# A decoder layer on eight cores: narrow filler matmuls ahead of the first scores, and a new written order of every engine's steps

## The chip, the cores and the metric

The kernel runs on the eight cores of one Trainium2 chip. Each core has five engines with an instruction stream of its own: TensorE (PE in the profile, its weight loads PEld), VectorE (DVE), ScalarE (ACT), GpSimd (POOL) and SyncE (SP), which issues the DMAs here. The cores do not talk to each other. The metric is device time in microseconds, and the time of a run is that of the slowest core.

## The reference

There are 32 items of 128 tokens with 128 features; each core takes four of them, called items 0 to 3 below. What is computed, cut to what matters:

```python
def reference(x, ctx, gamma, beta, W_qkv, W_out, w_gate, w_up, w_down):
    # self attention, 16 heads of 8, causal, window 32, on a layer norm of a layer norm
    x = x + attn(layernorm(x))          # attn(u) = softmax(q k^T) v W_out^T + u
    # cross attention, 16 heads of 8; keys and values are ctx itself
    x = x + xattn(layernorm(x), ctx, ctx)
    # feed forward with ternary weights and activations rounded to 8 bits
    u = layernorm(x)
    h = square(relu(bitlinear(u, w_gate))) * bitlinear(u, w_up)
    return x + bitlinear(h, w_down)

def bitlinear(x, w):
    scale = 127 / max(abs(x), axis=-1)
    return (round(x * scale) / scale) @ ternary(w).T
```

## The kernel before

Everything is written by hand, with one instruction stream for each engine and semaphores between them. The work of one item is cut into named steps. `ORDER_TEXT` lists them all in one line of text; a word such as `s1.0.2@4523` is step `s1`, part 0, item 2, and the digits after the @ are the PSUM banks that it writes. Each engine walks the text and issues those steps that are its own, in that order. So the text fixes, for each engine, what stands behind what; a step that has to wait holds up all later steps of its engine. The same text decides which earlier step must have emptied a bank before it is written again (`occupants`, `is_free`).

The steps that matter below, in the order in which an item goes through them:

- **Opening.** VectorE takes the statistics of x (`sstats`, L864), ScalarE the root (`spow`), VectorE normalises (`z`, L872), TensorE transposes (`zT`, L711), ScalarE takes that (`xn`, L468). Part 0 is item 0 alone and part 1 the other three together, whose x is loaded by a DMA of its own. TensorE then projects queries and keys (`qp`, `k0`, `kp`, L720) and values (`v`, L730). For item 0 VectorE spreads the keys over four slots (`sk1`, L878); for the others GpSimd does so (`sk2`, L369).
- **Self attention.** `s1` computes scores with tokens as rows (mask first, L589, then queries by keys, L602); VectorE takes their maxima in two halves (`smax`, L886). `s2` computes the scores again with keys as rows (L613, L619). TensorE turns the negative maxima (`snT`, L647), ScalarE takes them (`sntake`), TensorE adds them to `s2` (`sneg`, L658) and ScalarE takes the exponential in two halves (`sexp`, L508). `spv` is the product with the values (L681), `stake` its copy, `sOT` its turn (L694), `snorm` the division (L897, L899), `sOn` (L744) and `sonT` another turn, `sP` the output projection (L751), `x1` the residual (L909).
- **Cross attention.** The same with c in front: `xstats`, `xpow`, `xq` (L918) normalise, `cT` turns, `c1` and `c2` are the scores (L629, L638), `cmax`, `cnT`, `cneg`, `cexp`, `cpv`, `ctake`, `cOT`, `cnorm`. GpSimd spreads the context keys in four copies (`ck1`, L375, of the load `c_kT`) and the context values once (`cv`, L380).
- **Feed forward.** `x2` or, for the last item, `lx2`; `fstats` (L856, L858), `centre`, `fmax` (L947), `inv` (L952), `fac` (L958), `shift` or `lshift`; `xqT` turns (L765), `xqtake` takes; `gate` and `up` (L772, L780); `relu` (L539), `square` (L544), `gated` (L971), `hmax` (L976), `hinv`, `hfac`, `hshift`; `hT` (L791), `htake` (L557), `dn` (L800), `y` (L999), `store`.
- **Weights.** `wsum`, `wcross`, `wmean` and nine `wround` steps on GpSimd make the ternary weights.

`warm` is a filler: a matmul of zeros (L703) whose result nobody reads, put where TensorE would else stand idle. SyncE issues the loads once at the start: x of item 0, the first weights, x of the others, the second weights, the context transposed (`c_kT`), the context. The first lines of the stream that builds the scores read:

```python
pe.wait_ge(emptied["qp"], GROUP_OF[g] + 1)
if g == 0:
    pe.wait_ge(emptied["k0"], 1)
else:
    pe.wait_ge(s_k_alone, g)
```

## Time and profile before

| | us |
|---|---|
| median of 3 runs | 67.94 (67.87 to 68.05) |
| the profiled execution, whole | 67.47 |
| its slowest core, first to last instruction | 65.7 |
| its fastest core | 64.4 |
| PE busy on the slowest core | 55.7 (85%) |
| DVE busy | 44.0 (67%) |
| ACT busy | 40.7 (62%) |
| POOL busy | 34.2 (52%) |

The span is from a core's first instruction to its last; 1.8 us of the execution lie around it. Busy shares are means over the whole span; TensorE's contains fillers, and a single engine may be the limit in one stage and wait in the next. In the rows further down a line such as "6.45 0.69 DVE L878" is an instruction of VectorE from source line 878 that starts 6.45 us after the core's first instruction and lasts 0.69 us.

### The profile page before, as it was taken

What the parts mean: (1) busy time and instruction counts of PE and PEld (TensorE: products, weight loads), DVE (VectorE), ACT (ScalarE), POOL (GpSimd) and SP (SyncE); (2) the same over time, 40 slices, a digit from 0 to 9 for tenths busy, and PEclk for the clock granted to TensorE, in tenths of its full rate; (3) what the DMA queues carried; (4) which work ended last, traced back from release to release, by engine and by line L of the source; (5) the groups of instructions that cost most, each with busy time, mean ns of one, the idle gap of its engine ahead of it and who ended that gap; (6) DMA issues with size and microseconds to landing.
All of it is one profiled execution on the core that took longest, in us unless ns stands there. A gap on an engine that the chain in (4) does not pass through costs nothing.

```text
span 65.7 us, 2593 instructions; the slowest of 8 cores (64.4 to 65.7 us)
## 1 busy us (share of the span) xinstructions
PE 55.7 (85%) x1054; PEld 34.0 (52%) x1054; DVE 44.0 (67%) x125; ACT 40.7 (62%) x79; POOL 34.2 (52%) x96
## 2 busy tenths in 40 slices
PE   2988997899998989989989998988997797694930
PEld 1315565377676748763754763662672453223710
DVE  4640859675572008774984987975989858999450
ACT  5782212697228790359249429429698999689910
POOL 5572189889998881404004006562527674775300
PEclk9999999999999999999999999999999999999999
DMA  0699991000000000000000000000000000000022
...
DMA packets 1451, 2.25 MB, mean 34 GB/s; under 512 B 160, under 2 KB 1056, under 8 KB 1440
## 3 DMA queue, kind: packets, MB, share of 16 engines
...
q8 instruction: 8, 0.13, 0.8%
...
HBM read 1.84 MB, written 0.26 MB: 32 GB/s over the span
## 4 chain that ended last, share of the span: by engine, by line
PE 51%; DVE 22%; ACT 10%; issue 9%; DMA 3%; DVEq 0%; ACTq 0%
DVE c_neg L886 7%; PE psum L629 7%; PE psum L638 5%; PE psum L619 5%; PE psum L602 5%; PE psum L681 5%; PE psum L720 4%; PE psum L694 4%; ACT hidden L552 4%; DMA x_in<-in_x 3%; PE psum L791 3%; DVE hidden L971 2%; PE psum L589 2%; ACT xnT L468 2%; DVE z L872 2%
## 5 line engine op out<-in xcount | busy, mean ns | idle before, releaser
L886 DVE TENSOR_REDUCE c_neg<-psum 128x8 bf16<-128x1024 f32 x8 | 9.5, 1220 | 2.0 <-PE psum L629 2.0
L886 DVE TENSOR_REDUCE s_neg<-psum 128x8 bf16<-128x512 f32 x8 | 5.3, 684 | 7.0 <-PE psum L602 7.0
L508 ACT ACTIVATE s_exp<-psum 128x1024 f32<-128x1024 f32 x8 | 8.0, 1027 | 0.7 <-PE psum L658 0.6
L508 ACT ACTIVATE c_exp<-psum 128x1024 f32<-128x1024 f32 x8 | 7.8, 1021 | 0.7 <-PE psum L658 0.5
L703 PE MATMUL psum<-zeros 128*128 128x512 bf16 x19 | 7.0, 485 | 1.2 <-DVE zeros L816 1.2
L629 PE MATMUL psum<-c_k,c_q 32*128 32x512 f32 x32 | 4.6, 636 | 1.1 <-DVE x L909 0.8
L339 POOL TENSOR_SCALAR c_var<-c_mv 128x1 f32<-128x1 f32 x4 | 0.8, 191 | 8.8 <-DVE c_mv L858 8.8
L681 PE MATMUL psum<-c_exp,c_v 128*32 128x128 f32 x128 | 4.8, 277 | 0.5 <-ACT c_exp L508 0.5
L638 PE MATMUL psum<-c_q,c_k 32*128 32x128 f32 x128 | 4.7, 283 | 0.2
L619 PE MATMUL psum<-s_q,s_k 32*128 32x128 f32 x128 | 4.7, 283 | 0.0
L638 PEld LDWEIGHTS psum<-c_q,c_k 32*128 32x128 f32 x128 | 3.9, 186 | 1.3 <-DVE c_neg L886 1.3
L619 PEld LDWEIGHTS psum<-s_q,s_k 32*128 32x128 f32 x128 | 3.9, 186 | 1.0 <-issue 1.0
L681 PEld LDWEIGHTS psum<-c_exp,c_v 128*32 128x32 f32 x128 | 3.0, 109 | 2.7 <-ACT c_exp L508 1.5
L681 PE MATMUL psum<-s_exp,s_v 128*32 128x128 f32 x128 | 4.4, 276 | 0.0
L602 PE MATMUL psum<-s_k,s_q 32*32 32x256 f32 x128 | 4.1, 444 | 0.0
L703 PEld LDWEIGHTS psum<-zeros 128*128 128x128 bf16 x19 | 2.2, 121 | 3.1 <-DVE zeros L816 1.2
L681 PEld LDWEIGHTS psum<-s_exp,s_v 128*32 128x32 f32 x128 | 3.2, 109 | 0.9 <-issue 0.4
L422 POOL TENSOR_TENSOR x<-c_o,x 128x128 f32<-128x128 f32 x3 | 1.4, 455 | 4.3 <-DVE c_o L899 4.2
L791 PE MATMUL psum<-ident,hidden 128*128 128x128 f32 x16 | 2.5, 279 | 1.3 <-ACT hidden L552 1.0
L500 ACT CAST c_negT<-psum 128x128 bf16<-128x128 f32 x4 | 1.1, 266 | 3.9 <-PE psum L647 3.9
L369 POOL TENSOR_TENSOR s_k<-s_k,of_slot 128x512 f32<-128x512 f32 x3 | 3.1, 1041 | 0.5 <-ACT s_k L479 0.5
L515 ACT COPY s_oT<-psum 128x256 f32<-128x256 f32 x4 | 1.5, 377 | 3.0 <-PE psum L681 3.0
...
## 6 DMA issues: line engine op xcount, KB each, us to landing
...
c_kT<-in_ctx_t SPq DMA_DIRECT2D x1, 256.0 KB, 7.6
c_kn<-in_ctx_k SPq DMA_DIRECT2D x1, 256.0 KB, 7.8
...
```

What stands on the lines that cost most here:

```text
L369: G.tensor_tensor(s_k1[:, g], s_k[:, token(g)].unsqueeze(1).to_broadcast([128, HPC, S]), of_slot[:].unsqueeze(2).to_broadcast([128, HPC, S ...
L508: nc.scalar.activation(exp[:, g % EXPS, 2 * half:2 * half + 2, :], two_banks(scores, g, half), ACT.Exp, scale=SCALE).then_inc(emptied[scor ...
L552: nc.scalar.activation(hidden[:, g, :], hidden[:, g, :], ACT.Identity, bias=plus_round[:, 0:1], scale=h_small[:, g, 3:4]).then_inc(h_shift ...
L602: last = mm(bank("s1", g, i)[by_head(c, BLOCK), 0:HPC * SEEN], s_q[rows, queries], s_k1[rows, g, :, first:first + SEEN], start=False, stop ...
L619: mm(bank("s2", g, i)[:, by_head(j, S)], s_k1[rows, g, j, :], s_q[rows, token(g)], start=False, stop=False, skip_group_check=True)
L629: last = mm(bank("c1", g, i), c_q[rows, g, :], c_k1[rows, :, token(g)], start=True, stop=True, skip_group_check=True)
L638: mm(bank("c2", g, i)[:, by_head(j, S)], c_k1[rows, j, token(g)], c_q[rows, g, :], start=(j == 0), stop=False, skip_group_check=True)
L681: last = mm(to[VC * two:VC * (two + 1), by_head(i, S)], v[:, g].rearrange("p h c -> p (h c)")[:, first:first + VC], exp[:, g % EXPS, 2 * i ...
L694: last = tr(bank(name, g)[:, by_head(two, S)], oT[:, g, by_head(two, S)], ident[:])
L703: mm(bank("warm", i), zeros[:, 0:128], zeros[:], start=True, stop=True, skip_group_check=True)
L791: last = tr(bank("hT", g)[:, at], hidden[:, g, at], ident[:])
L886: V.tensor_reduce(neg[:, g, 2 * half:2 * half + 2, 0:HPC], two_banks(name, g, half)[:, :, 0:HPC * width] .rearrange("p i (j k) -> p i j k" ...
```

## The change

The step `warm` gets a second width: with item 1 in its word it streams 128 columns, with item 0 512 as before. `ORDER_TEXT` is replaced by another order of the same steps, with other banks. Before there were 19 wide fillers, eight of them ahead of the first `s1`; now there are six wide and 21 narrow ones ahead of it, one narrow one right behind it, and ten wide ones from the last item's cross attention on. Nothing else in the code differs: no other step is added, removed or changed in itself. The order of the four engines differs in many places; the lines below hold those that the text comes to, "..." stands for the others.

```diff
 ORDER_TEXT = """
-const.0.0 warm.0.0@7 negs.0.0 fill.0.0 warm.1.0@7 slots.0.0 warm.2.0@7 sfill.0.0 const.1.0 warm.3.0@7 sstats.0.0
-warm.4.0@7 slots.1.0 spow.0.0 sbase.0.0 warm.5.0@7 cfill.0.0 z.0.0 sbase.1.0 seen.0.0@0 zT.0.0@1 seentake.0.0
-sbase.2.0 warm.6.0@7 xn.0.0 k0.0.0@1 qp.0.0@0 sk1.0.0 warm.7.0@7 qtake.0.0 sstats.0.1 s1.0.0@6701 spow.0.1 sbase.0.1
-s2.0.0@2345 smax.0.0 z.0.1 sbase.1.1 smax.1.0 zT.0.1@6 sbase.2.1 snT.0.0@7 xn.0.1 v.0.0@0 wsum.0.0 vtake.0.0 kp.0.1@6
-sntake.0.0 ck1.0.0 cv.0.0 sneg.0.0 ktake.0.1 wcross.0.0@7 sexp.0.0 sk2.0.1 qp.0.1@0 wmean.0.0 v.0.1@1 qtake.0.1
-ck1.1.0 sexp.1.0 s1.0.1@2367 sk2.0.2 vtake.0.1 spv.0.0@0 smax.0.1 ck1.2.0 spv.1.0 sk2.0.3 smax.1.1 s1.0.2@4523
-stake.0.0 s2.0.1@0167 wround.0.0 smax.0.2 wround.1.0 smax.1.2 ck1.3.0 snT.0.1@4 sOT.0.0@5 sntake.0.1 snT.0.2@2
-snorm.0.0 sntake.0.2 wround.2.0 sneg.0.1 sexp.0.1 s2.0.2@2345 wround.3.0 wround.4.0 sexp.1.1 sOn.0.0@0 wround.5.0
-sneg.0.2 spv.0.1@1 sexp.0.2 wround.6.0 spv.1.1 sonT.0.0 wround.7.0 stake.0.1 s1.0.3@6723 sexp.1.2 wround.8.0 sOT.0.1@1
-sP.0.0@0 smax.0.3 spv.0.2@4 snorm.0.1 spv.1.2 x1.0.0 sOn.0.1@5 xstats.0.0 stake.0.2 s2.0.3@6701 sonT.0.1 smax.1.3
-xpow.0.0 xq.0.0 sOT.0.2@2 snT.0.3@3 sP.0.1@5 snorm.0.2 sntake.0.3 cT.0.0@4 x1.0.1 sneg.0.3 cqtake.0.0 xstats.0.1
...
-cOT.0.0@1 cnT.0.1@0 cT.0.2@4 cnorm.0.0 sP.0.3@5 cntake.0.1 cqtake.0.2 x1.0.3 cneg.0.1 x2.0.0 xstats.0.3 cexp.0.1
-c1.0.2@0145 fstats.0.0 xpow.0.3 centre.0.0 cexp.1.1 cpv.0.1@2 cmax.0.2 fpow.0.0 cpv.1.1 fmax.0.0 cmax.1.2 c2.0.2@6701
...
-cpv.1.2 cmax.1.3 gate.0.0@6 ctake.0.2 c2.0.3@0145 relu.0.0 square.0.0 fmax.0.1 cnT.0.3@2 cOT.0.2@3 inv.0.1 fprod.0.1
-cntake.0.3 fac.0.1 up.0.0@6 cnorm.0.2 shift.0.1 cneg.0.3 gated.0.0 cexp.0.3 xqT.0.1@3 warm.8.0@7 warm.9.0@7 hmax.0.0
-x2.0.2 cexp.1.3 cpv.0.3@2 hinv.0.0 yscale.0.0 hfac.0.0 fstats.0.2 hshift.0.0 cpv.1.3 centre.0.2 fpow.0.2 fmax.0.2
-xqtake.0.1 inv.0.2 hT.0.0@4 ctake.0.3 fac.0.2 fprod.0.2 shift.0.2 cOT.0.3@5 gate.0.1@2 htake.0.0 cnorm.0.3 xqT.0.2@3
-up.0.1@0 relu.0.1 lx2.0.3 dn.0.0@1 xqtake.0.2 centre.0.3 square.0.1 fmax.0.3 gate.0.2@3 fstats.0.3 up.0.2@2 relu.0.2
-warm.10.0@7 inv.0.3 fpow.0.3 fac.0.3 warm.11.0@7 lshift.0.3 square.0.2 gated.0.1 xqT.0.3@3 fprod.0.3 warm.12.0@7
-xqtake.0.3 hmax.0.1 gate.0.3@3 up.0.3@0 gated.0.2 relu.0.3 warm.13.0@7 warm.14.0@7 hinv.0.1 warm.15.0@7 yscale.0.1
-hmax.0.2 square.0.3 warm.16.0@7 warm.17.0@7 hfac.0.1 warm.18.0@7 yscale.0.2 hinv.0.2 gated.0.3 hshift.0.1 hfac.0.2
-hmax.0.3 hshift.0.2 hT.0.1@0 hinv.0.3 yscale.0.3 htake.0.1 hfac.0.3 hT.0.2@3 hshift.0.3 y.0.0 htake.0.2 hT.0.3@0
-store.0.0 dn.0.1@1 htake.0.3 dn.0.2@3 y.0.1 y.0.2 store.0.1 dn.0.3@0 store.0.2 y.0.3 store.0.3
...
+fill.0.0 warm.0.0@7 negs.0.0 const.0.0 warm.1.0@7 warm.2.0@7 sfill.0.0 const.1.0 slots.0.0 warm.3.0@7 sstats.0.0
+cfill.0.0 warm.4.0@7 slots.1.0 sbase.0.0 warm.5.0@7 spow.0.0 warm.6.1@7 warm.7.1@7 warm.8.1@7 sbase.1.0 z.0.0
+seen.0.0@0 warm.9.1@7 sbase.2.0 seentake.0.0 warm.10.1@7 zT.0.0@1 warm.11.1@7 xn.0.0 warm.12.1@7 warm.13.1@7
+warm.14.1@7 warm.15.1@7 warm.16.1@7 qp.0.0@1 sstats.0.1 k0.0.0@0 qtake.0.0 warm.17.1@7 warm.18.1@7 warm.19.1@7
+warm.20.1@7 sk1.0.0 warm.21.1@7 spow.0.1 sbase.0.1 warm.22.1@7 warm.23.1@7 warm.24.1@7 warm.25.1@7 z.0.1 warm.26.1@7
+s1.0.0@6701 sbase.1.1 warm.27.1@5 zT.0.1@2 smax.0.0 sbase.2.1 xn.0.1 smax.1.0 s2.0.0@4567 wsum.0.0 ck1.0.0 snT.0.0@0
+kp.0.1@1 sntake.0.0 ck1.1.0 qp.0.1@0 ktake.0.1 cv.0.0 sneg.0.0 qtake.0.1 wcross.0.0@1 sk2.0.1 sexp.0.0 v.0.0@2
+wmean.0.0 v.0.1@3 sk2.0.2 vtake.0.0 sexp.1.0 s1.0.1@4501 wround.0.0 spv.0.0@2 vtake.0.1 smax.0.1 wround.1.0 spv.1.0
+smax.1.1 s1.0.2@6745 wround.2.0 stake.0.0 wround.3.0 s2.0.1@2301 smax.0.2 wround.4.0 smax.1.2 wround.5.0 snT.0.1@6
+sOT.0.0@7 sntake.0.1 snT.0.2@4 snorm.0.0 wround.6.0 sntake.0.2 sneg.0.1 sexp.0.1 s2.0.2@4567 sk2.0.3 sexp.1.1 ck1.2.0
+sneg.0.2 wround.7.0 spv.0.1@2 sexp.0.2 spv.1.1 wround.8.0 sOn.0.0@3 stake.0.1 s1.0.3@0145 ck1.3.0 sonT.0.0 sexp.1.2
+sOT.0.1@3 spv.0.2@2 smax.0.3 sP.0.0@6 snorm.0.1 spv.1.2 x1.0.0 sOn.0.1@3 stake.0.2 xstats.0.0 s2.0.3@0167 sonT.0.1
+smax.1.3 xpow.0.0 xq.0.0 sOT.0.2@4 snT.0.3@5 sP.0.1@3 snorm.0.2 sntake.0.3 cT.0.0@2 x1.0.1 sneg.0.3 cqtake.0.0
+xstats.0.1 sexp.0.3 c1.0.0@4523 xpow.0.1 sexp.1.3 sOn.0.2@0 cmax.0.0 spv.0.3@1 sonT.0.2 spv.1.3 xq.0.1 cmax.1.0
...
+cexp.0.1 c1.0.2@6723 fstats.0.0 xpow.0.3 centre.0.0 cexp.1.1 cpv.0.1@4 fmax.0.0 fpow.0.0 cmax.0.2 fprod.0.0 cpv.1.1
+inv.0.0 cmax.1.2 c2.0.2@0167 ctake.0.1 fac.0.0 cOT.0.1@4 xq.0.3 cnT.0.2@5 shift.0.0 cnorm.0.1 cT.0.3@2 cntake.0.2
...
+square.0.0 xqT.0.1@0 cnT.0.3@1 cOT.0.2@2 cntake.0.3 up.0.0@3 xqtake.0.1 cnorm.0.2 cneg.0.3 gated.0.0 up.0.1@0 cexp.0.3
+x2.0.2 gate.0.1@1 warm.28.0@2 fstats.0.2 relu.0.1 centre.0.2 cpv.0.3@6 fpow.0.2 fmax.0.2 cexp.1.3 warm.29.0@7 inv.0.2
+hmax.0.0 fprod.0.2 square.0.1 hinv.0.0 cpv.1.3 fac.0.2 hfac.0.0 shift.0.2 gated.0.1 ctake.0.3 xqT.0.2@4 hshift.0.0
+yscale.0.0 hmax.0.1 cOT.0.3@5 xqtake.0.2 cnorm.0.3 yscale.0.1 hT.0.0@0 lx2.0.3 gate.0.2@1 htake.0.0 up.0.2@5
+centre.0.3 fmax.0.3 relu.0.2 inv.0.3 dn.0.0@4 fac.0.3 lshift.0.3 square.0.2 y.0.0 xqT.0.3@1 fstats.0.3 warm.30.0@7
+store.0.0 xqtake.0.3 gated.0.2 fpow.0.3 gate.0.3@1 up.0.3@0 hmax.0.2 relu.0.3 warm.31.0@7 fprod.0.3 warm.32.0@7
+warm.33.0@7 hinv.0.1 square.0.3 warm.34.0@7 hfac.0.1 hinv.0.2 warm.35.0@7 hfac.0.2 hshift.0.1 warm.36.0@7 gated.0.3
+yscale.0.2 hshift.0.2 hmax.0.3 hT.0.1@1 htake.0.1 hinv.0.3 yscale.0.3 hT.0.2@0 hfac.0.3 hshift.0.3 dn.0.1@1 htake.0.2
+hT.0.3@5 y.0.1 dn.0.2@4 store.0.1 htake.0.3 warm.37.0@7 y.0.2 store.0.2 dn.0.3@5 y.0.3 store.0.3
 """
...
             def warm(g, i):
 
+                columns = 128 if g else 512
                 is_free(pe, "warm", i)
                 if i == 0:
                     pe.wait_ge(zeros_set, 1)
-                mm(bank("warm", i), zeros[:, 0:128], zeros[:], start=True, stop=True, skip_group_check=True)
+                mm(bank("warm", i)[:, 0:columns], zeros[:, 0:128], zeros[:, 0:columns], start=True, stop=True,
+                   skip_group_check=True)
 
             def z_turn(p, i):
                 is_free(pe, "zT", p)
```

Step by step, in the order of each engine:

- TensorE, opening: five narrow fillers around `seen`, six between `zT.0.0` and the projections, ten between `k0` and `s1.0.0`; `qp.0.0` ahead of `k0.0.0`; `zT.0.1` directly behind `s1.0.0`, ahead of `s2.0.0`; `kp` and `qp` of the other items ahead of `sneg.0.0`, both `v` steps behind it.
- VectorE, opening: `sstats.0.1` ahead of `sk1.0.0`, `z.0.1` ahead of `smax.0.0`. ScalarE: `cfill` ahead of `spow`. GpSimd: `fill` ahead of `const`; `ck1.1.0` ahead of `cv.0.0` and `sk2.0.1`; seven `wround` steps ahead of `sk2.0.3`.
- Middle: `sneg.0.2` and `spv` of item 1 ahead of `sOn.0.0`; `xq.0.1` and `xq.0.2` between the two halves of `cmax` of the item before; `xqT.0.0` and its take ahead of `cneg.0.2` and `cexp.0.2`; `fmax.0.1` and `inv.0.1` ahead of `cmax.0.3`.
- Tail: `xqT.0.1` ahead of `cnT.0.3`; `gate` and `up` of item 1 ahead of `cpv.0.3`; `relu.0.1` between `cexp.0.3` and `cexp.1.3`, `square.0.1` and `shift.0.2` ahead of `ctake.0.3`; `gated.0.1` and `hmax.0.1` ahead of `cnorm.0.3`; `fstats.0.3` behind `lshift.0.3`; `y.0.0` directly behind it; `dn.0.1` ahead of `hT.0.3`.

## Rows read from the trace of the kernel before

**Rows 1.** Span and mean granted TensorE clock of two of the eight cores

```profile
core 3: 65.7 us, clock 1.000
...
core 7: 65.1 us, clock 1.000
```

**Rows 2.** Granted TensorE clock in 40 slices, the slowest core (page, part 2)

```profile
PEclk9999999999999999999999999999999999999999
```

**Rows 3.** Timeline, core 3, opening: start us, us, engine, line, operation, out<-in, count, idle before

```profile
1.18 2.74 PE L703 MATMUL psum<-zeros 128*128 128x512 bf16 x6 [1.18 <-DVE zeros L816]
...
2.56 0.43 SPq L305 DMA_DIRECT2D c_kT<-in_ctx_t  x1
...
6.45 0.69 DVE L878 TENSOR_TENSOR s_k<-psum,of_slot 128x512 f32<-128x512 f32 x1 [2.13 <-PE psum L720]
...
7.06 0.67 DVE L864 BATCH_NORM_STATS2 s_bn<-x_in 128x6 f32<-128x128 f32 x3
...
7.39 1.40 PE L602 MATMUL psum<-s_k,s_q 32*32 32x256 f32 x32
...
9.51 0.85 DVE L872 TENSOR_SCALAR z<-x_in,s_mv,s_rstd 128x128 f32<-128x128 f32 x3
...
10.27 0.69 DVE L886 TENSOR_REDUCE s_neg<-psum 128x8 bf16<-128x512 f32 x1
...
14.89 0.90 PE L602 MATMUL psum<-s_k,s_q 32*32 32x256 f32 x32
```

**Rows 4.** Timeline, core 4, opening

```profile
5.89 0.69 DVE L878 TENSOR_TENSOR s_k<-psum,of_slot 128x512 f32<-128x512 f32 x1 [1.67 <-PE psum L720]
...
6.82 0.80 PE L602 MATMUL psum<-s_k,s_q 32*32 32x256 f32 x29
...
13.77 0.91 PE L602 MATMUL psum<-s_k,s_q 32*32 32x256 f32 x32
```

**Rows 5.** Timeline, core 7, around the second item's keys

```profile
11.68 0.69 POOL L375 TENSOR_SCALAR c_k<-c_kT,of_slot 128x512 f32<-128x512 f32 x1
...
12.35 0.63 POOL L380 TENSOR_SCALAR c_v<-c_kn 128x512 f32<-128x512 f32 x1
...
12.94 1.04 POOL L369 TENSOR_TENSOR s_k<-s_k,of_slot 128x512 f32<-128x512 f32 x1
...
14.44 0.91 PE L602 MATMUL psum<-s_k,s_q 32*32 32x256 f32 x32
```

**Rows 6.** DMA issues of core 7: KB each, us from issue to landing

```profile
c_kT<-in_ctx_t SPq DMA_DIRECT2D x1, 256.0 KB, 8.8
```

**Rows 7.** Chain that ended last, core 3, middle: start us, us, what

```profile
21.74 0.26 PE psum L744
...
22.39 1.03 ACT s_exp L508
...
23.56 0.33 PE psum L589 x16
```

**Rows 8.** Timeline, core 3, tail

```profile
49.78 1.94 ACT L508 ACTIVATE c_exp<-psum 128x1024 f32<-128x1024 f32 x2 [0.18 <-PE psum L658]
...
53.53 0.26 DVE L897 RECIPROCAL c_rs<-psum 128x16 f32<-128x16 f32 x1 [0.54 <-PE psum L694]
...
54.00 0.58 ACT L539 ACTIVATE hidden<-psum 128x512 f32<-128x512 f32 x1
...
54.81 0.29 DVE L947 TENSOR_REDUCE f_small<-xc 128x1 f32<-128x128 f32 x1
...
55.43 0.13 DVE L952 RECIPROCAL f_small<-f_small 128x1 f32<-128x1 f32 x1
...
57.50 1.46 PE L703 MATMUL psum<-zeros 128*128 128x512 bf16 x6
...
58.82 0.69 DVE L971 TENSOR_TENSOR hidden<-hidden,psum 128x512 f32<-128x512 f32 x1
...
62.84 0.38 PE L800 MATMUL psum<-wq,hT 128*128 128x128 bf16 x4 [0.33 <-ACT hT L557]
```

10 lines of the change are left out of this document (5 added, 5 removed).

## The prediction

> **What bounds the kernel now.** I read the spans of all cores first, because the time is that of the slowest of eight. Core 3 is the slowest with 65.7 us and core 7 has 65.1 [rows 1]. Then I looked for the place where the cores part, by laying the timelines of several cores beside each other. They part in the opening, and nowhere later: the product of queries and keys of the second item (L602, second time) starts at 14.89 on core 3 and at 14.44 on core 7 [rows 3, 5]. From there to the end is 65.7 - 14.89 = 50.8 us on the one core and 65.1 - 14.44 = 50.7 on the other. So whatever the opening gives or takes until that product comes through to the end one for one, and the rest can be treated as a body of its own.
>
> Why is core 3 late? The page's clock row reads full speed in every slice [rows 2], but the durations say that it is not so from the start. The six wide fillers at the start take 2.74 us, the six in the tail 1.46 [rows 3, 8]; allowing for the tail of the last one that is about 0.43 and 0.22 us each, or 512 columns at 1.2 and at 2.4 GHz. The first product of queries and keys then takes 1.40 us on core 3 and 0.80 on core 4 [rows 3, 4]. So core 3 still runs its first scores at 1.2 GHz and core 4 runs them at 2.4. Before that both engines had done the same: six fillers in a row, then single pieces with gaps. With so little work between 4 and 7 us it was left to chance which core rose in time. All told core 3's second product comes 14.89 - 13.77 = 1.12 us after core 4's [rows 3, 4]; 0.6 of it is the slow first product itself, and the 0.56 by which the masked keys (L878) start later, 6.45 against 5.89, are partly the clock's and partly the loads'. I price a late clock at 0.6 to 1.1 us.
>
> **The fillers.** The wide ones ahead of the first scores were eight; now six wide and 21 narrow ones stand there, in the gaps where TensorE waits. No row shows a 128x128 filler. The nearest is the down projection, which also loads a 128x128 bf16 weight for each 128 columns: four take 0.38 us and, with some 0.22 for the last one to drain, that is 55 ns from one to the next at 2.4 GHz [rows 8]; at half the clock I estimate 110. The ten between the key projection and the first scores cost 0.55 to 1.1 us. They stand beside the masked keys, which take 0.69 us [rows 3] after some 0.3 for the projection to come out. At 2.4 GHz they are hidden whole; at 1.2 GHz the excess is 0.1. The six between the transpose and the projections cost 0.33 to 0.66 and stand beside ScalarE's take of about half a microsecond and the waits around it; the five around the mask copy cost 0.55 and delay only that copy, which nothing awaits until 7 us. I take zero for all of them, with 0 to 0.2 as bounds. What they buy: TensorE has work all through the stretch in which core 3 had gaps, so I expect every core to be at 2.4 GHz when the first scores begin. That is 0.6 to 1.1 us on a core such as core 3, and nothing on core 7 or 4.
>
> **The opening's new order.** VectorE now does the statistics of the three other items before the masked keys, not behind them, and their normalisation before the first maxima. The statistics took 0.67 us at 7.06 and the normalisation 0.85 us at 9.51, between the two halves of the maxima; the second half ended at 10.96 [rows 3]. VectorE had been idle 2.13 us ahead of the masked keys [rows 3], so the statistics are hidden there if the other items' x has landed. The query projection now goes ahead of the key projection, which puts the masked keys back by a projection (0.15 to 0.3), and ScalarE's second fill goes ahead of the root, which I put at 0.1 because the fill fits almost whole into ScalarE's wait for the first statistics. In sum the masked keys come 0 to 0.4 later and the second half of the maxima 0.85 earlier: a gain of 0.3 to 0.8 for a core that has the clock.
>
> **A wait that takes its place.** GpSimd now does two of the context key copies (L375) and the context values (L380) before the second item's masked keys (L369); it was one copy. Each copy holds GpSimd for 12.35 - 11.68 = 0.67, the values for 0.59, the masked keys for 1.04 [rows 5]. On core 7 the context keys are issued at 2.56 and need 8.8 us to land [rows 3, 6], so they land at 11.36; 11.36 + 0.67 + 0.67 + 0.59 + 1.04 and 0.1 for the hand-over is 14.4, where the product starts at 14.44 today [rows 5]. So on core 7 the opening gains nothing: TensorE comes earlier and waits for GpSimd, and behind the waiting product stand all of TensorE's later steps. Core 3 gains 1.1 to 1.4.
>
> **The body.** In the middle the second sum of maxima of item 2 is put ahead of the turn of item 0's output (L744). That turn takes 0.26 us on the chain, the exponential follows right behind at 22.39, and the fourth item's scores wait for it at 23.56 [rows 7]: a gain of 0.26 (0.1 to 0.35). Two normalisations of the cross-attention's queries now stand between the halves of the maxima; by a third of the 0.85 us row [rows 3] each takes 0.28, most of it beside TensorE's other work, and I take a loss of 0.1 (0 to 0.3).
>
> In the tail the second item's feed-forward comes sooner. The last item's two exponentials ran back to back from 49.78 for 1.94 us; now that item's relu, 0.58 us [rows 8], stands between them, and its transpose ahead of the last maxima's turn: 0.55 + 0.1 later. From the end of the exponentials, 51.72, to the last normalisation, 53.53, were 1.81 us. Now a square (0.55 until it hands on), a gating and a maximum (0.69 each, by the gating's row [rows 8]) stand ahead of it on VectorE: 1.95, so 0.14 more. Against that the last item's statistics leave the chain: its largest value ended at 55.10 and the reciprocal began at 55.43 [rows 8], where it could have begun at 55.12: 0.31 back. The gating of the last item, at 58.82 [rows 8], waits for its own square, not for VectorE, so the two operations that left VectorE's tail give nothing by themselves. One down projection now goes ahead of the last transposes: 0.05. The tail is 0.65 + 0.14 - 0.31 + 0.05 = 0.53 longer, bounds 0 and 0.9. The body as a whole is -0.26 + 0.1 + 0.53, a loss of about 0.35, bounds -0.3 and +0.9.
>
> **The sum.** Core 7 comes to 65.1 + 0 + 0.35 = 65.5, core 3 to 65.7 - 1.25 + 0.35 = 64.8. The slowest is 65.5, 0.2 less than today, so the profiled execution's 67.47 becomes 67.3. The median of the runs shown is 67.94, higher by 0.47. If that has nothing to do with what is changed, the median becomes 67.8. But there is a reading that explains it: a core whose loads are as late as core 7's and whose clock is as late as core 3's would span 65.1 + 0.6 to 1.1, 65.7 to 66.2, and with the 1.8 us around the span give 67.5 to 68.0. Such a core would drop to 65.5 as well, and the median to 67.3. I take the middle, 67.55, which is 0.4 us or 0.6% faster.
>
> **Rivals.** *The tail costs nothing.* If relu fits while ScalarE would wait for TensorE anyway, or the last item is bound by VectorE's load more than I read, the body gains 0.1 to 0.3 and the time is about 67.0. For it speaks that a gating and a maximum leave VectorE's last stretch; against it, that the two exponentials ran without a gap.
> *No change.* The late clock stays on some core, or another core's wait takes its place exactly: 67.9. Within 0.3%, 0.2 us, this kernel cannot be told from the one before. Core 4 had its clock without narrow fillers, so part of what core 3 loses is luck. The Trainium skill, "TensorE: Matmul & The Clock Gate", Part 1, says the same of the chip: how many matmuls run at the low clock differs between runs of one kernel, and the ramp costs under 1% of a typical span. The two cores here agree with the first half; 1.12 us on 65.7 is more than the second half says, and by that half, an estimate of at most 0.66, the gain would stay below 0.7 even without the losses.
> *Slower: GpSimd's order.* The second product starts 3.05 us after the context keys land, where it was 2.4. Once they land later than 11.9 on some core, its 15.0 passes the start that core 3 has today; with the body's 0.35 a landing at 12.2 gives 15.25 + 50.75 + 0.35 = 66.35 and 68.2 to 68.5. On core 7 they land at 11.36, so it wants 0.5 to 0.8 us more.
>
> **How the numbers follow.** My forecast, 67.55 within 67.2 to 67.8: 0.35. Tail for nothing, about 67.0: 0.18. No change, 67.75 to 68.15: 0.22. Slower by GpSimd's order or by the body's upper bound, 68.15 to 68.7: 0.25. Faster by over 0.3% is then 0.53, the same 0.22, slower 0.25. The range goes from 66.9 to 68.3, which leaves out about one in ten on either side.
>
> **What would show it.** Right: the first product of queries and keys takes about 0.8 us on every core; no idle time ahead of the transposes of the other items; the second product starts at 14.5 or less on the slowest core, and there GpSimd's masked keys end it; in the tail a relu between the last two exponentials and no statistics ahead of the last reciprocal. From the second product to the end would be 51.1, not 50.75. Wrong: some core's first product still takes 1.4; narrow fillers that go on after the masked keys are ready; a stretch from the second product to the end under 50.7 or over 51.6, which would put the mistake in the body.

## The result and the profile after

The changed kernel is slower: 69.12 us (median of 68.68, 68.83, 69.42 and 69.57) against 68.0 for the kernel before on the same chip, a ratio of 1.018 (95% interval 1.013 to 1.023). The forecast was 67.55 within 66.9 to 68.3. Ratios, here and below, leave out executions in which one die fell back or which took over 1.5% more than the fastest of their kernel; one late core is enough for that, so the ratios flatter the fastest kernels below, which lose two of six executions (h1), three of seven (c1) and three of six (g3).

Spans of four of the eight cores, changed kernel, its profiled execution (68.68 us):

```profile
core 1: 65.6 us, clock 1.000
...
core 3: 66.0 us, clock 1.000
...
core 5: 66.8 us, clock 1.000
...
core 7: 66.9 us, clock 1.000
```

Core 3, the slowest before with 65.7 [rows 1], is now 66.0, and core 7 has gone from 65.1 to 66.9. The opening is not where it went. Core 3's opening (timeline: start, length, engine, line, operation; the lines of the changed kernel stand 2 to 4 further down than before):

```profile
1.18 3.06 PE L706 MATMUL psum<-zeros 128*128 128x512 bf16 x9 [1.18 <-DVE zeros L820]
...
5.18 0.50 PE L706 MATMUL psum<-zeros 128*128 128x128 bf16 x6
...
6.52 0.72 PE L706 MATMUL psum<-zeros 128*128 128x128 bf16 x10
...
6.80 0.69 DVE L882 TENSOR_TENSOR s_k<-psum,of_slot 128x512 f32<-128x512 f32 x1 [0.48 <-PE psum L724]
...
7.73 0.85 PE L604 MATMUL psum<-s_k,s_q 32*32 32x256 f32 x32
...
8.69 1.29 DVE L890 TENSOR_REDUCE s_neg<-psum 128x8 bf16<-128x512 f32 x2 [0.43 <-PE psum L604]
...
14.21 0.89 PE L604 MATMUL psum<-s_k,s_q 32*32 32x256 f32 x32
...
15.14 1.29 DVE L890 TENSOR_REDUCE s_neg<-psum 128x8 bf16<-128x512 f32 x2 [0.58 <-PE psum L604]
```

The first product takes 0.85 where it took 1.40 [rows 3]: core 3 now has 2.4 GHz by its first scores, and so have all eight (0.84 to 0.86). The two halves of the first maxima follow each other without the normalisation between them. The second product starts at 14.21, not 14.89.

Core 7, from the context keys to the last sum:

```profile
10.03 1.35 POOL L377 TENSOR_SCALAR c_k<-c_kT,of_slot 128x512 f32<-128x512 f32 x2
...
12.24 2.04 POOL L371 TENSOR_TENSOR s_k<-s_k,of_slot 128x512 f32<-128x512 f32 x2 [0.25 <-ACT s_k L481]
...
13.94 0.89 PE L604 MATMUL psum<-s_k,s_q 32*32 32x256 f32 x32
...
14.87 1.29 DVE L890 TENSOR_REDUCE s_neg<-psum 128x8 bf16<-128x512 f32 x2 [0.58 <-PE psum L604]
...
63.31 0.35 DVE L1003 SCALAR_TENSOR_TENSOR y_out<-psum,h_small,x 128x128 f32<-128x128 f32 x1 [0.65 <-PE psum L804]
```

The second product starts 0.5 earlier than in [rows 5]. But from it to the end are 66.9 - 13.94 = 53.0 us, where the prediction said 51.1. Two stretches make that up. I cut the span at two rows that every core has: the third row of maxima (L890, the second item's first) and the last sum (L1003). Between them lie 63.31 + 0.35 - 14.87 = 48.79 us on core 7. Before, this stretch took 47.76 to 47.86 on all cores (mean 47.82); now 48.72 to 49.09 (mean 48.87). I call it the body. Before, it is so much the same on all cores that the mean over the eight cores of another kernel shows a change of 0.1 to 0.2. Behind the last sum come the stores: 1.94 to 1.97 on every core before, now 1.97 to 2.01 on four cores, 2.56 on core 5 and 3.18 to 3.25 on cores 0, 6 and 7.

The transfers of core 7 from 62 to 67 us, and SyncE's wait for the last of them:

```profile
DMA  0000002851006720004067200000010000000000
...
q1 hardware_dynamic: 432, 0.20, 14.1%
q8 instruction: 1, 0.02, 1.1%
...
out<-y_out SPq DMA_DIRECT2D x3, 64.0 KB, 2.3
```

```profile
SPq L130 <- DMA out<-y_out: 2.5, 1, 2.5
```

and of core 1 from 62 to 66 us:

```profile
DMA  0000000387200058610000005862000000000000
...
q1 hardware_dynamic: 432, 0.20, 16.8%
...
out<-y_out SPq DMA_DIRECT2D x3, 64.0 KB, 1.6
```

```profile
SPq L130 <- DMA out<-y_out: 1.3, 1, 1.3
```

Core 7 has one packet more, of kind instruction, 16 KB long. Most of its store packets come to an end as on core 1, at 64.90, and then a lone digit stands about 1 us behind: 18 packets, one after another, from 65.18 to 65.93. The piece runs from 64.28 for 0.90 us, so it ends as the first of them starts. I read that as packets queued behind the piece on one DMA engine; the trace does not name the engine of a packet. Queue q8 brought eight such pieces on every core before, the last at 48.4 to 49.6 us; they come about every 256 of TensorE's instructions (on core 7 now when 240, 494, 745, 1053, 1265, 1520, 1746 and 2063 of them have started, 260 apart in the mean), so I take them for its code. In the changed kernel six cores fetched a ninth, at 63.0 to 64.3 us. On cores 2 and 3 it was through by 64.1, ahead of the last store, whose time stayed at 2.00 and 1.97; on the four others it lay amid the last store. Without it the slowest core would have been core 5, by an estimate of 15.21 to its third row of maxima, 49.01 of body and 1.97 of stores: 66.2 us, not 66.9. The Trainium skill, "Runtime: NRT & Kernel Launch", Instruction fetch mechanics, says that an engine's instruction memory is refilled in blocks of 16 KiB, 256 instructions, over a DMA queue of its own, and that the cost is mostly hidden. Size and pitch agree with the trace. "Mostly hidden" does not hold where nothing comes after: 0.6 to 1.3 us on those four cores.

The tail on core 7, for [rows 8]:

```profile
49.52 1.02 ACT L510 ACTIVATE c_exp<-psum 128x1024 f32<-128x1024 f32 x1 [0.30 <-PE psum L660]
...
50.44 0.59 ACT L541 ACTIVATE hidden<-psum 128x512 f32<-128x512 f32 x1
...
50.92 1.03 ACT L510 ACTIVATE c_exp<-psum 128x1024 f32<-128x1024 f32 x1
...
52.49 0.69 DVE L975 TENSOR_TENSOR hidden<-hidden,psum 128x512 f32<-128x512 f32 x1
...
53.22 0.69 DVE L980 TENSOR_REDUCE h_small<-hidden 128x1 f32<-128x512 f32 x1
...
53.82 0.25 DVE L901 RECIPROCAL c_rs<-psum 128x16 f32<-128x16 f32 x1
...
55.11 0.29 DVE L951 TENSOR_REDUCE f_small<-xc 128x1 f32<-128x128 f32 x1
...
55.43 0.17 DVE L956 RECIPROCAL f_small<-f_small 128x1 f32<-128x1 f32 x1
```

The relu stands between the last two exponentials, the gating and the maximum of the second item end as the last normalisation (53.82) begins, and the reciprocal follows the largest value with no statistics between. That is what was foreseen, and at nearly the foreseen prices. The row at 49.52, the first half of the last item's exponential, cuts the body into a middle and a tail. Before, on core 3, that half starts at 49.78 [rows 8] and the third row of maxima is

```profile
15.83 1.29 DVE L886 TENSOR_REDUCE s_neg<-psum 128x8 bf16<-128x512 f32 x2 [0.69 <-PE psum L602]
```

From the one to the other were 49.78 - 15.83 = 33.95 us; on core 7 now they are 49.52 - 14.87 = 34.65. Over all eight cores the means are 33.91 and 34.72. So 0.81 of the body's 1.05 is lost in the middle, before the tail begins. By the same means the last exponential is 0.48 later behind the relu, the last normalisation 0.07 more behind the gating and the maximum, and the reciprocal gets 0.30 back: the tail loses 0.24.

### The profile page after: what moved, and what is told of

It reads as the page before. It is cut to its first block, busy times and chain, and to the rows that moved or that the text cites. A ratio compares the mean times of both kernels' runs of the same rounds, so it can differ in the third digit from the quotient of the medians.

```text
span 66.9 us, 2629 instructions; the slowest of 8 cores (65.6 to 66.9 us)
## 1 busy us (share of the span) xinstructions
PE 55.7 (83%) x1073; PEld 34.7 (52%) x1073; DVE 44.5 (66%) x125; ACT 40.8 (61%) x79; POOL 34.4 (51%) x96
## 4 chain that ended last, share of the span: by engine, by line
PE 62%; DVE 17%; ACT 10%; issue 5%; DVEq 0%
PE psum L683 8%; PE psum L640 7%; PE psum L621 7%; PE psum L706 6%; PE psum L631 5%; PE psum L604 4%; DVE c_neg L890 4%; PE psum L696 4%; PE psum L724 3%; PE psum L615 2%; ACT c_exp L510 2%; ACT hT L559 2%; PE psum L591 2%; ACT hidden L541 2%; ACT hidden L546 2%
## 5 line engine op out<-in xcount | busy, mean ns | idle before, releaser
L890 DVE TENSOR_REDUCE c_neg<-psum 128x8 bf16<-128x1024 f32 x8 | 9.7, 1218 | 1.9 <-PE psum L631 1.8
L706 PE MATMUL psum<-zeros 128*128 128x128 bf16 (+1 forms) x38 | 8.2, 353 | 1.2 <-DVE zeros L820 1.2
L890 DVE TENSOR_REDUCE s_neg<-psum 128x8 bf16<-128x512 f32 x8 | 5.2, 683 | 6.0 <-PE psum L604 6.0
L706 PEld LDWEIGHTS psum<-zeros 128*128 128x128 bf16 x38 | 3.8, 118 | 4.4 <-issue 2.5
L502 ACT CAST s_negT<-psum 128x128 bf16<-128x128 f32 x4 | 1.1, 265 | 5.1 <-PE psum L649 5.1
L604 PE MATMUL psum<-s_k,s_q 32*32 32x256 f32 x128 | 3.5, 384 | 0.0
L559 ACT ACTIVATE hT<-psum,minus_round 128x512 bf16<-128x512 f32 x4 | 2.7, 687 | 1.0 <-PE psum L795 0.9
```

Source lines behind the costliest of these rows:

```text
L559: nc.scalar.activation(hT[:, g].rearrange("p c n -> p (c n)"), bank("hT", g), ACT.Identity, bias=minus_round[:, 0:1]).then_inc(emptied["hT ...
L604: last = mm(bank("s1", g, i)[by_head(c, BLOCK), 0:HPC * SEEN], s_q[rows, queries], s_k1[rows, g, :, first:first + SEEN], start=False, stop ...
L706: mm(bank("warm", i)[:, 0:columns], zeros[:, 0:128], zeros[:, 0:columns], start=True, stop=True, skip_group_check=True)
L890: V.tensor_reduce(neg[:, g, 2 * half:2 * half + 2, 0:HPC], two_banks(name, g, half)[:, :, 0:HPC * width] .rearrange("p i (j k) -> p i j k" ...
```

## The experiments

Eighteen kernels ran. The body is the mean over eight cores; "stores" is the time from the last sum to the end; a ratio is against the kernel before on the same chip, and kernels without one were executed once.

| kernel | body | stores | ratio (95%) |
|---|---|---|---|
| before | 47.82 | 1.94-1.97 | 1 |
| changed | 48.87 | 1.97-3.25 | 1.018 (1.013-1.023) |
| a1, no narrow fillers | 48.93 | 1.94-1.98 | 1.035 (1.030-1.040) |
| a2, same columns joined | 48.89 | 1.94-2.02 | 1.012 (1.007-1.017) |
| b1, before with more code | 47.85 | 1.94-1.97, one 3.72 | 1.006 (1.003-1.009) |
| h1, new opening, old body | 47.82 | 1.95-2.01 | 0.988 (0.983-0.993) |
| c1, h1 + early maxima | 47.66 | 1.95-2.04 | 0.986 (0.982-0.989) |
| c2, h1 + three steps between | 48.55 | 1.95-1.98 | |
| c3, a2 with none between | 49.04 | 1.94-1.98 | 1.013 (1.007-1.019) |
| c4, a2 with relu behind | 49.14 | 1.94-2.04 | |
| e1, a2 with tail undone | 52.05 | 1.94-1.97 | |
| e2, e1 + none between | 51.81 | 1.94-2.04 | |
| e3, c1 + late statistics | 47.72 | 1.95-2.06 | 0.999 (0.995-1.002) |
| e4, changed, 14 fillers | 48.91 | 1.94-1.99 | 1.011 (1.007-1.016) |
| g1, h1 + norms between | 48.06 | 1.94-1.99 | |
| g2, a2, last item first | 51.92 | 1.94-1.99 | |
| g3, e3 with 8 fillers | 47.68 | 1.94-2.01 | 0.988 (0.983-0.994) |
| g4, e4 with more code | 48.81 | 1.94-1.98 | 1.010 (1.005-1.016) |
| k1, changed again | 48.96 | 1.97-3.51 | 1.020 (1.014-1.025) |
| k2, changed, one filler more | 48.94 | 1.94-3.58 | 1.015 (1.008-1.021) |

**The fillers and the code.** a1 leaves the narrow fillers out, a2 joins them, b1 cuts the wide tail fillers of the kernel before, h1 puts the new opening (with a2's fillers) ahead of the old body.

```diff
# a1: every warm.N.1 taken out
-zT.0.0@1 warm.11.1@7 xn.0.0 warm.12.1@7 warm.13.1@7
+zT.0.0@1 xn.0.0
# a2: the second number of a filler becomes its width in 128 columns
-                columns = 128 if g else 512
+                columns = 128 * g if g else 512
-warm.6.1@7 warm.7.1@7 warm.8.1@7 sbase.1.0
+warm.6.3@7 sbase.1.0
# b1, in the order of before; each of warm.13 to warm.18 so
-warm.13.0@7
+warm.13.1@7 warm.14.1@7 warm.15.1@7 warm.16.1@7
# h1: a2's order up to s1.0.1 on TensorE (wmean, vtake.0.1, sbase.2.1 on the others), then before's, banks two further
-s1.0.1@2367 spv.0.0@0
+s1.0.1@4501 spv.0.0@2
```

> The changed kernel without its 22 narrow fillers; all other steps stay in the new order. The code theory: TensorE then has 2203 instructions instead of 2247, its code is fetched in 8 pieces of 16 KB and not 9, nothing queues ahead of the last stores, and the stores land some 2.0 us after the last sum on every core (they take up to 3.2 in the changed kernel). Without a late clock that is 69.1 - 1.2 = 67.9; where a core keeps the low clock up to its first scores, 0.6 to 1.1 more on it, so 67.8 to 68.7 in all. The order theory: the time went into the body's new order alone, the fillers have nothing to do with it, and the time stays at 69.1 or rises to 69.7 with the late clock.

> The changed kernel with its 22 narrow fillers joined into 8 of 128 to 512 columns each, the same columns in the same gaps; 14 fillers fewer, 28 TensorE instructions fewer, 2219 in all. The code theory: 8 pieces of code, no ninth among the last stores, every core at 2.4 GHz by its first scores as in the changed kernel, the stores land 2.0 us after the last sum: 69.1 - 1.2 = 67.9, bounds 67.7 and 68.3, that is about as fast as the kernel before, since the body's order eats the opening's gain. The order theory: 69.0 to 69.3, no change against the changed kernel, as TensorE does the same work in the same places.

> The kernel before with its six wide tail fillers cut into 24 of 128 columns: the same columns in the same place, nothing else changed, 36 TensorE instructions more, 2247 as in the changed kernel. The code theory: a ninth piece of code is fetched at 61 to 64 us, beside the last stores, on most cores, and the time rises from 68.0 by 0.8 to 1.2, to 68.8 to 69.2. If instead the order of the steps is all that counts, the time stays at 67.9 to 68.1.

> The changed kernel's opening (all engines up to the second item's first product, the narrow fillers joined into 8 of the same columns) in front of the body of the kernel before, about 2221 TensorE instructions. If the opening is worth 0.6 us on the slowest core, as the two traces show by the third row of maxima, and the body of before costs 47.85 us from there, then 68.0 - 0.6 = 67.4, bounds 67.1 and 67.6. If the opening's gain belongs to the body's order (its waits only move along), 67.9 to 68.1. By the code theory 8 pieces of code; with a ninth it would be 68.4.

a1 was the slowest of the four, at 70.3, and missed its range: no ninth piece, but the new order without its fillers is late on every core. The first and the second product of core 2:

```profile
8.33 1.40 PE L602 MATMUL psum<-s_k,s_q 32*32 32x256 f32 x32
...
16.61 0.89 PE L602 MATMUL psum<-s_k,s_q 32*32 32x256 f32 x32
```

All eight cores are like this one or nearly so; the third row of maxima starts at 15.7 to 17.5, with the fillers at 14.7 to 15.2. The fillers do what they are for, and the new order needs them more than the old one did. a2 has no ninth piece and its stores land in 2.0 on all cores, but its time fell by 0.6% and not by the 1.7% expected: in four of six executions one core reached 67 us. What made it late there is not in a trace. Two causes that would do it are. One is seen on core 7 of the profiled execution:

```profile
11.64 1.36 POOL L376 TENSOR_SCALAR c_k<-c_kT,of_slot 128x512 f32<-128x512 f32 x2 [1.66 <-DMA c_kT<-in_ctx_t]
...
13.56 2.04 POOL L370 TENSOR_TENSOR s_k<-s_k,of_slot 128x512 f32<-128x512 f32 x2
...
14.75 0.73 PE L603 MATMUL psum<-s_k,s_q 32*32 32x256 f32 x32 [0.35 <-POOL s_k L370]
```

This is the wait that the prediction named: keys that land at 11.6 hold the second product until 14.75. In the changed kernel's profile they landed by 10.0 there. That core spans 66.3, so this alone was not enough. The other is the clock: in c4 below, with the same opening, two cores still take 1.40 and 1.39 for their first product and come to the third row of maxima at 16.3 and 16.2, which with 48.9 and 2.0 makes 67.2. Over all profiles the first product is that slow on 4 of 16 cores with the old opening (before, b1), on 9 of 112 with joined fillers and on none of 24 with the narrow ones (changed, k1, k2).

b1 rose by 0.6%, 0.4 us, less than expected. Its profile has the ninth piece on three cores: on core 0 at 63.3 us, where the stores take 3.72, and on cores 1 and 4 only after the last sum's store. SyncE's wait on core 0 and on core 5:

```profile
SPq L130 <- DMA out<-y_out: 3.0, 1, 3.0
```

```profile
SPq L130 <- DMA out<-y_out: 1.2, 1, 1.2
```

h1 came out a little better than expected: 0.988 of 67.83 is 67.0, and the median of all six executions is 67.22. The opening by itself is worth 0.6 to 0.8 us, and the body, 47.82, is that of before to the hundredth. So the changed kernel loses this gain and 1.1 us more behind the second product.

**The body, part by part.** c1, c2 and g1 add one part each to h1; c3 and c4 take one out of a2.

```diff
# c1
-sOn.0.0@2 sneg.0.2
+sneg.0.2 sOn.0.0@2
# c2
-sP.0.0@2 spv.0.2@6 spv.1.2
+spv.0.2@6 sP.0.0@2 spv.1.2
-sOn.0.3@2 cpv.0.0@3 cpv.1.0
+cpv.0.0@3 sOn.0.3@2 cpv.1.0
-cpv.0.2@1 cpv.1.2 gate.0.0@0
+cpv.0.2@1 gate.0.0@0 cpv.1.2
# c3: c2's three moves the other way, in a2
# c4
-cexp.0.3 relu.0.1 cexp.1.3
+cexp.0.3 cexp.1.3 relu.0.1
# g1
-cmax.0.0 cmax.1.0 xq.0.1
+cmax.0.0 xq.0.1 cmax.1.0
-cmax.0.1 cmax.1.1 xq.0.2
+cmax.0.1 xq.0.2 cmax.1.1
```

> The opening alone (the run h1), plus one step of the changed kernel's middle: the second sum of maxima of item 2 ahead of the turn of item 0's output. In the run h1 the stretch from the third row of maxima to the last sum is 47.77 to 47.88 us on all cores, so an effect of 0.1 is seen on every core. If the 0.37 us that this step gains at item 2's exponentials carries through, the stretch becomes 47.45 (47.4 to 47.6) and the time 66.8. If the next step waits for something else (VectorE's maxima or the turn of item 0's output, now later), it stays at 47.7 to 47.85 and the time at 67.1 to 67.3.

> The opening alone (the run h1), plus the three places where the changed order puts a full-array step of TensorE between the two halves of a tiled product: the out projection of item 0 between the halves of item 2's product, the turn of item 3's output between those of item 0's cross product, the gate of item 0 between those of item 2's. Nothing else moves. If the place itself costs (weights of a full-array step and of a tiled one cannot be loaded while the other runs), each second half comes 0.3 to 0.5 later than in h1 and the stretch from the third row of maxima to the last sum grows from 47.8 by 0.5 to 1.1, to 48.3 to 48.9. If the second half waited for the exponentials anyway, it stays within 0.1 of 47.8.

> The opening alone (h1), plus the normalisations of items 1 and 2 between the halves of the cross maxima, as in the changed order. The prediction's term is a loss of 0.1 (0 to 0.3) each on the way to the next scores. If they sit on the chain, the stretch from the third row of maxima to the last sum goes from 47.8 to 47.9 to 48.3; if TensorE's work hides them, it stays within 0.05.

> The changed kernel with joined fillers (the run a2), with these three steps taken out from between the halves again: two ahead of the first half, the gate behind the second. If they are what the body lost by, the stretch from the third row of maxima to the last sum falls from 48.7 to 49.1 to about 48.0 (47.8 to 48.3), and the time from 68.8 to 68.0. If the loss lies with the normalisations between the maxima and with the tail's order, it stays above 48.5 and the time at 68.5 to 68.8.

> The run a2, with the second item's relu behind the last exponential and no longer between the last two. By the prediction's term the relu costs 0.55 there: the last exponential ends 0.45 to 0.55 earlier than in a2 and the stretch to the last sum falls from 48.7 to 49.1 to 48.2 to 48.6. If VectorE sets the pace behind the exponentials (the square, gating and maximum of the second item, which then come later), it falls by less than 0.2.

c2 is the find: +0.73, of which the first place makes 0.3, the second nothing and the third 0.4. The first place, TensorE in h1 (core 4), where the out projection (L754) stands ahead of the two halves of item 2's product (L682):

```profile
24.32 0.39 PE L754 MATMUL psum<-w,s_onT 128*128 128x128 f32 x2
24.63 1.08 PE L682 MATMUL psum<-s_exp,s_v 128*32 128x128 f32 x32
25.65 0.33 PE L747 MATMUL psum<-ident,s_o 128*128 128x128 f32 x1
```

and in c2 (core 0), where it stands between them:

```profile
24.22 0.64 PE L682 MATMUL psum<-s_exp,s_v 128*32 128x128 f32 x16
24.79 0.49 PE L754 MATMUL psum<-w,s_onT 128*128 128x128 f32 x2
25.21 0.65 PE L682 MATMUL psum<-s_exp,s_v 128*32 128x128 f32 x16
25.79 0.33 PE L747 MATMUL psum<-ident,s_o 128*128 128x128 f32 x1
```

The same three steps take 25.65 - 24.32 = 1.33 us together and 25.79 - 24.22 = 1.57 with the projection in the middle: 0.24 more, with no wait shown. At the second place the same kind of step costs nothing, as the second half waited for the exponential in h1 anyway. At the third place the gate waits for ScalarE's xqT, with the second half queued behind it, and the last exponentials come another 0.4 later; that is mostly a wait. The Trainium skill, "TensorEngine Tiling (Array Packing)", Key Properties, says that a change of the tiling mode drains TensorE; two changes more for 0.24 us agree with it, though no row shows the drain itself.

c1's 0.39 at item 2's exponentials shrinks to 0.16 at the end, with cores from 47.33 to 47.93. g1 costs 0.24 for two normalisations.

Taking parts out gives little back. c3 leaves the body at 49.04: the second halves come 0.15, 0.30 and 0.44 earlier than in a2, but at the third place ScalarE's relu (L540) now waits for the later gate with item 2's take behind it (0.34 later than in a2), and the last exponentials come 0.16 later. c4 shows the same in the tail: the last exponential comes 0.45 earlier, near the price of the relu, but the square of the second item comes 0.18 later, VectorE's gating waits for it, and the last normalisation behind them comes 0.17 later. Two cores were slower still (49.28 and 49.66), with the low clock from 55.5 and 57.3 us on.

**The tail.** e1 and e2 put more of the old tail into a2, g2 takes only the queues apart that c4 pointed at. All three keep a2's banks.

```diff
# e1
-cexp.0.3 relu.0.1 cexp.1.3 square.0.1 shift.0.2 ctake.0.3
+cexp.0.3 cexp.1.3 shift.0.2 ctake.0.3 relu.0.1 square.0.1
-gated.0.1 hshift.0.0 hmax.0.1 cnorm.0.3
+hshift.0.0 cnorm.0.3
-lshift.0.3 y.0.0
+lshift.0.3 gated.0.1 hmax.0.1 y.0.0
# e2: e1 and c3's moves, and relu.0.0 behind ctake.0.2
# g2: e1's moves on VectorE alone, ctake.0.3 ahead of shift.0.2, cOT.0.3 ahead of xqT.0.2
```

> The run a2 (the changed order with joined fillers, 48.7 to 49.1 us from the third row of maxima to the last sum), with the tail's order of the kernel before for the second item alone: its relu and square on ScalarE behind the take of the last products, its gating and its maximum on VectorE behind the last shift. The run c4, which moved the relu alone, gained 0.40 at the last exponential and lost it where the last normalisation (L901) waits behind the second item's gating. If that gating and the maximum are the wait, the last normalisation starts at 38.0 to 38.3 after the third row instead of 38.9 and the stretch falls to 48.1 to 48.4. If the tail is bound by the exponentials, which begin 0.66 later than in h1, it stays above 48.6.

> The run e1, and the three full-array steps taken out from between the halves of the products, this time with the relu of the first item behind the take of item 2's products on ScalarE, which held that take up in the run c3. What is left of the changed body is the earlier sum of maxima, the two normalisations between halves of maxima and the statistics behind the last shift. If the splits are the rest of the loss, the stretch falls to 47.4 to 47.8, that is to h1's 47.8 or below. If the normalisations between the maxima cost 0.3 as well, 47.9 to 48.2.

> The run a2, with three changes of the tail: the take of the last products ahead of the third item's shift on ScalarE, the turn of the last item's output ahead of the third item's transpose on TensorE, and the second item's gating and maximum behind the last shift on VectorE. The relu stays between the last two exponentials. If the last item's chain waits in these queues, its last normalisation (L901) starts at 38.4 to 38.6 after the third row instead of 38.9, and the stretch to the last sum falls from 48.7 to 49.1 to 48.3 to 48.7. If the exponentials set it, no change.

All three are 3 us slower, and on all eight cores first of all for one wait. Core 4 of a2, the turn of the first item's hidden values (`hT`, L794):

```profile
54.38 0.63 PE L794 MATMUL psum<-ident,hidden 128*128 128x128 f32 x4 [0.30 <-ACT hidden L553]
```

and core 4 of e1, with VectorE's gating of the second item (L974):

```profile
55.88 0.68 DVE L974 TENSOR_TENSOR hidden<-hidden,psum 128x512 f32<-128x512 f32 x1
56.61 1.11 PE L794 MATMUL psum<-ident,hidden 128*128 128x128 f32 x4 [2.96 <-DVE hidden L974]
```

The words `up.0.1@0` and `hT.0.0@0` name the same bank. `hT` of item 0 may write it only when the gating of item 1 has read it, and these runs moved that gating behind the last shift. So TensorE stands still for 2.96 or 2.97 us in e1 and e2 and 2.68 in g2, on each core, with the last items' gates queued behind. That is 2.7 of the 3.2 us that e1 lost against a2. The edit made a wait that neither the old tail nor the changed one has. I overlooked it.

The clock comes on top. The clock row of e1's page (40 slices), and core 4 of e1 and then of a2 from 55 to 62 us (busy time of TensorE, its weight loads, VectorE, ScalarE and GpSimd, granted clock):

```profile
PEclk9999999999999999999999999999999955559999
...
55.00:62.00 7.00, 5.05 (x16) 2.35 (x18) 4.74 (x16) 3.62 (x8) 1.99 (x7) 0.53 0.03 9
```

```profile
55.00:62.00 7.00, 4.95 (x32) 2.50 (x30) 6.07 (x21) 6.08 (x10) 3.91 (x14) 1.00 0.03 9
```

On all 24 cores of the three kernels it falls to 1.2 GHz during the wait or within 1.0 us of its end, and the mean over these 7 us is 0.51 to 0.76. The five cores of e1 with 0.51 to 0.59 have bodies of 52.0 to 52.5, the three with 0.76 have 51.6 to 52.0: some 0.5 apart, so the clock is the smaller part.

What the tail's order costs by itself these runs cannot tell, as the wait hides it. Up to the wait they show one thing: the last normalisation starts 39.0, 38.75 and 38.9 us after the third row of maxima, 39.05 in a2, so the queues that c4 pointed at were worth 0.3 at most.

**The statistics, and the code once more.** e3 and g3 are c1 with fstats.0.3 behind lshift.0.3, with 14 and with 8 fillers in the opening; e4 is the changed kernel with 14.

```diff
# e3, g3
-fmax.0.3 fstats.0.3 inv.0.3 fac.0.3 lshift.0.3
+fmax.0.3 inv.0.3 fac.0.3 lshift.0.3 fstats.0.3
# e3, e4: columns as in a2
-warm.11.1@7 xn.0.0 warm.12.1@7 warm.13.1@7
+xn.0.0 warm.11.2@7
# g4: each of three wide tail fillers of e4 into four narrow ones
# k1: the changed kernel, unaltered; k2:
-warm.35.0@7
+warm.35.0@7 warm.40.0@7
```

> The opening of the changed kernel with 14 fillers in place of its 22 narrow ones (the same columns, 128 or 256 wide), the body of the kernel before, and two steps of the changed body: the sum of maxima of item 2 ahead of the turn of item 0's output, and the last item's statistics behind its last shift. By the prediction's terms the second is worth 0.31: the stretch from the third row of maxima to the last sum goes from 47.66 (mean of the run c1) to 47.3 to 47.4, and the time to 66.4 to 66.9. If the reciprocal did not wait for the statistics, 47.6 and 66.7 to 67.2. 2233 instructions of TensorE: 8 pieces of code.

> The changed kernel with 14 fillers of 128 or 256 columns in place of its 22 narrow ones, the same columns in the same gaps; 2231 TensorE instructions. The code theory: 8 pieces and not 9, the stores land 2.0 us after the last sum on every core, and where all cores are at 2.4 GHz by their first scores the time is 67.9 to 68.3; the joined fillers of a2 are wider (up to 512) and left one core late in most of its runs, so if width matters for the clock this one is faster than a2's 68.8. If the ninth piece is not what costs, 68.8 to 69.2.

> The run e3 with the 8 joined fillers of h1 instead of 14; 2221 TensorE instructions instead of 2233. The stretch from the third row of maxima to the last sum should stay at 47.7. If e3's 68.0 came from a ninth piece of code that was fetched after the last matmul (66.6 and 66.9 us on two cores) and held up the program's end outside the span, this one takes 66.8 to 67.2, and its time is its longest span plus 1.8 as in the other runs. If the statistics' place cost the time, it stays at 67.8 to 68.1.

> The run e4 (68.55), with three wide tail fillers cut into twelve of 128 columns: the same columns in the same place, 18 more TensorE instructions, 2249. The code theory: a ninth piece is fetched among the last stores on most cores, y to end goes from 1.97 to 2.5 to 3.3 there, and the time to 69.0 to 69.6, as the changed kernel's 69.1. If the changed kernel is slower than e4 for its fillers' width, this one stays at 68.4 to 68.7.

> The changed kernel, unaltered. If the ninth piece belongs to the program, it is there again on most cores among the last stores, y to end is 2.5 to 3.3 us on these, and the ratio to the kernel before is 1.013 to 1.023 as it was; the runs e4 and g4, the same body without it, have 1.011 and 1.010. If it is a matter of one execution or one loading of the program, there are 8 pieces now, y to end is 1.97 on all cores, and the ratio falls to 1.008 to 1.013.

> The changed kernel with one more filler of 512 columns in the tail's row of six, 2249 TensorE instructions as in g4. If the exact count decides (the end of the program against the pieces), there is no ninth piece, as in g4, and the ratio is 1.008 to 1.013. If the narrow fillers of the opening decide, or chance, it is there on most cores, or on some, and the ratio is 1.013 to 1.025.

In the old body the statistics gave nothing: the last item's reciprocal comes 0.54 earlier in e3 than in h1, but xqT (L536) waits on ScalarE behind the third item's square, 0.25 earlier only, and 0.1 is left at the end. Bodies of 47.72 and 47.68 against c1's 47.66 are no change. In the changed kernel the same move does give its 0.30: there the reciprocal is 1.06 behind the kernel before and the last sum 1.05, so nothing takes it back.

e3 was nevertheless no faster than the kernel before, and this was not in its span. Its times lie 1.9 to 3.0 us above its longest span, where all other kernels but b1 (up to 2.4) lie 1.7 to 1.95 above theirs. On two cores its profile has the ninth piece after the end of their spans of 64.8, at 66.6 and 66.9 us. With g3, 12 TensorE instructions fewer, this is gone, and the ratio is 0.988. That the late piece is what held up the end fits this, but the profiled execution of e3 lies only 1.9 above, so no trace shows it.

My idea that a count of instructions decides it fell with g4: 2249 instructions and no ninth piece on any core, while k2 with the same 2249 had one on six cores and k1, the changed kernel's 2247, on seven. Queue q8 of g4 (core 3) and of k2 (core 5):

```profile
q8 instruction: 8, 0.13, 0.7%
```

```profile
q8 instruction: 9, 0.15, 1.0%
```

What decides it was not found; the two differ in where the additional fillers stand, in the tail and in the opening. What it does to the stores is plain: in all profiles the stores take over 2.1 us only on cores with a ninth piece, and never over 2.06 on cores with eight. Its weight on the time is less so. The same order of steps took 1.010 to 1.012 without it (a2, e4, g4) and 1.015 to 1.020 with it (changed, k1, k2), about 0.6%, 0.4 us, and the intervals overlap. But the first three have joined fillers, and ten of their 18 executions lie at 68.8 to 69.1, each with one core at 66.8 to 67.3; the other eight lie at 68.0 to 68.3. Against these the piece costs nearer 1 us.

The best versions are h1, c1 and g3, 1.2 to 1.4% faster than the kernel before by the ratios. The medians of all their executions, 67.22, 67.51 and 67.51 against 67.83, 67.93 and 67.77, make it 0.4 to 0.9%. The intervals overlap, so none of the three is shown to be better than the others; all are 2 to 3% faster than the changed kernel. They do not cure the late core for good: in c1's profile two cores still came to full clock only at 10 us. The old body behind the narrow fillers, which left no core late, was not run.

## Why the prediction was wrong

**What bounds the kernel** held up to the last sum. The opening sets a core's lead and the body after it is the same on all cores, to 0.1 us before and to 0.4 in the changed kernel. At the stores, which take 1.97 to 3.25 there, the cores part a second time.

**The fillers** held as far as they were priced: ten take 0.72 us and six 0.50, which is 55 ns from one to the next, and all cores have the clock. But "I take zero for all of them" is a step that failed: it left out that 19 more fillers are 38 more instructions to fetch. The stores then meet a ninth piece of code. In the profiled execution it makes the slowest core 66.9 and not an estimated 66.2.

**The opening's order**: from 15.83 to 15.21 on the slowest core at the third row of maxima, and 0.6 to 0.8 us on the time in h1. That is more than the 0.2 that I left of it. "On core 7 the opening gains nothing" was wrong for the profiled execution, where the context keys were there by 10.0. GpSimd's masked keys, 1.04 us from 12.24 on, were done at 13.3, and TensorE came to the second item's scores only at 13.8. It was right in its mechanism, as a2's core 7 shows with keys at 11.64 and the second product held until 14.75.

**The body** is the step that failed most. "A loss of about 0.35, bounds -0.3 and +0.9": it is 1.05 longer. The product to the end, "51.1", was 51.7 on core 1, which has no ninth piece (65.6 - 13.93). Of its two terms the tail was priced well and the middle was not:

- Tail: +0.53 said, of which 0.1 is a transpose ahead of the row where I cut; +0.24 measured. Relu 0.55 said, 0.48 measured; VectorE 0.14 said, 0.07 measured (the 1.95 in its sum should be 1.93); statistics -0.31 said, -0.30 measured.
- Middle: -0.26 + 0.1 = -0.16 said, +0.81 measured. This is the term that failed.
- Early maxima: -0.26 said, -0.16 measured (c1).
- Normalisations between maxima: +0.1 said, +0.24 measured (g1).
- Three full-array steps between halves of products: not seen at all, +0.73 measured (c2). Both orders were there to be compared; I followed what each step waits for and not what stands on either side of it on TensorE.

The last three, each measured by itself in the old body, add up to 0.81, what the middle lost. That they do so to the hundredth is chance, since they are not a chain of independent terms. Laid over the kernel before, the changed one is 0.29 ahead at item 2's first exponential, 0.12 behind after the first of the three steps, 0.34 and 0.54 behind after the two normalisations, 0.66 at item 2's cross exponentials and 0.81 at the last item's. The same places lose there, by other shares. Taken out of the new body again, the three steps give back 0.24 in e2 against e1 and nothing in c3.

**The rivals.** "Tail for nothing" had the wrong sign of the whole; "no change" was refuted; "slower" had the right sign, but 69.12 lies above its 68.15 to 68.7 too, and its mechanism, GpSimd's order, was seen on one core of a2 without being what decided. The signature that I gave for a mistake in the body, over 51.6 from the second product to the end, is what came, on every core.
